# Moving one PSUM copy behind the next exponential in ScalarE's order of an attention loop

## Chip, cores and metric

The kernel runs on one core of a Trainium2 chip. The metric is the device time of one execution in microseconds (us), lower is better. The kernel before has a median of 1714.48 us over 3 runs.

## What is computed

A stack of eight residual layers over x, 16 batches of 128 tokens of 256 numbers each (gated cross-attention and feed-forward blocks with different attention and expert variants). Two of the layers contain a multi-head softmax attention with 16 heads of 16 numbers. Cut to these:

```python
# inside _L0_ffn_ref: self-attention, 4 groups of K and V shared by 4 heads each, causal
scores = jnp.einsum('bghsd,bgtd->bghst', Q, K) / jnp.sqrt(jnp.float32(D_K))
mask = jnp.triu(jnp.full((S, S), -1000000000.0, dtype=scores.dtype), k=1)
attn = jax.nn.softmax(scores + mask, axis=-1)
out = jnp.einsum('bghst,bgtd->bghsd', attn, V)
...
# _L1_xattn_ref: cross-attention, 16 heads, no mask
scores = jnp.einsum('bqhd,bkhd->bhqk', q, k) * scale
attn = jax.nn.softmax(scores, axis=-1)
out = jnp.einsum('bhqk,bkhd->bqhd', attn, v)
```

Everything else (layer norms, mixture-of-experts layers, the other attentions) is not touched.

## The kernel before

The kernel is written with an explicit program for each engine. Each stage is a block: five engine programs that meet at a barrier at its end. Between engines, semaphores say how far each has come, and an engine does its instructions strictly in the order written.

`attention_core` is the stage for both attentions, called once with the tag `l0a` (causal) and once with `l1a`. It runs over 32 steps, h = 0 to 31: step h is batch h // 2 and one half (8) of the heads. The work of one step:

- GpSimd (line 515) makes `KBD`, keys masked by head.
- TensorE, `scores(h)`: lines 535 (mask, only in `l0a`) and 538 write the scores to two PSUM banks, 8 heads by 128 keys, 1024 columns.
- VectorE: `largest(h)` (line 599) takes the negative maximum of each row, `shift(h)` (line 606) adds it and writes `E`.
- ScalarE: the exponential of `E` in place (line 656).
- TensorE, `turn(h)` (line 548): 8 transposes of `E` to PSUM.
- ScalarE, `copy(h)` (line 641): that result to `PT`, a ring of two.
- TensorE, `values(h)` (line 562): 8 products with `V`, into the PSUM bank `OT`; the values carry a column of ones, so `OT` also gets the row sums.

Once in two steps, for batch b:

- ScalarE, `columns(b)` (line 647): copies `OT` from PSUM to `OS`. It needs `values(2b + 1)`.
- TensorE, `turn_rows(b)` (line 574): 4 transposes of `OS` back into PSUM. It needs `columns(b)` and the norm of b-1.
- VectorE, `sums(b)` (line 614) and `norm(b)` (line 619): the reciprocal of the sums and the product with it.

The orders in which the engines take these are written out by hand. TensorE's round h is: `scores(h)`; for odd h of 5 and more `turn_rows((h - 5) // 2)`; `turn(h - 2)`; `values(h - 3)`. Behind `turn_rows(b)`, which is in round 2b + 5, thus stand `turn(2b + 3)`, `values(2b + 2)` and `scores(2b + 6)`. VectorE's round h is `largest(h)`, for even h of 6 and more `sums((h - 6) // 2)`, `shift(h)`, and for those h `norm((h - 6) // 2)`. ScalarE's round is the one that the change edits:

```python
for h in range(STEPS + 4):
    if 2 <= h < STEPS + 2:
        copy(h - 2)
    if h >= 4 and h % 2 == 0:
        columns((h - 4) // 2)
    if h < STEPS:
        # wait for shift(h), then the exponential of step h
```

So before the change `columns(b)` is in round 2b + 4, between `copy(2b + 2)` and the exponential of step 2b + 4.

Of the kernel before, what the change touches and what calls it, by code (L numbers as in the profile page):

```python
# [80 lines left out]
def build(nc, I, out):  # L81
# [20 lines left out]
    with top:  # L102
# [379 lines left out]
        def attention_core(tag, QT, KT, V, AO, groups, causal):  # L482
# [6 lines left out]
            with ExitStack() as c:  # L489
# [16 lines left out]
                STEPS = 2 * B  # L506

                with nc.Block() as block:
                    @block.gpsimd
                    def _(pool):  # L510
                        for h in range(STEPS):
                            b, chunk = h // 2, h % 2
                            if h >= KR:
                                pool.wait_ge(s_s, h - KR + 1)
                            nc.gpsimd.tensor_tensor(  # L515
                                KBD[:, h % KR, :, :],
                                KT[:, chunk, b * S:(b + 1) * S].rearrange("p (o s) -> p o s", o=1)
                                .broadcast_to([P, 4, S]),
                                CONST[:, C_HEAD:C_HEAD + 4].rearrange("p (h o) -> p h o", o=1)
                                .broadcast_to([P, 4, S]),  # L520
                                ALU.mult).then_inc(s_kbd, 1)
# [113 lines left out]
                    @block.scalar  # L635
                    def _(act):
                        def copy(h):
                            act.wait_ge(s_turn, h + 1)
                            if h >= PR:
                                act.wait_ge(s_pv, h - PR + 1)  # L640
                            nc.scalar.copy(PT[:, h % PR, :], TP).then_inc(s_pt, 1)

                        def columns(b):
                            act.wait_ge(s_pv, 2 * b + 2)
                            if b >= 1:
                                act.wait_ge(s_row, b)
                            nc.scalar.copy(OS[:, :], OT).then_inc(s_os, 1)

                        for h in range(STEPS + 4):
                            if 2 <= h < STEPS + 2:  # L650
                                copy(h - 2)
                            if h >= 4 and h % 2 == 0:
                                columns((h - 4) // 2)
                            if h < STEPS:
                                act.wait_ge(s_shift, h + 1)
                                nc.scalar.activation(E[:, h % ER, :], E[:, h % ER, :], ACT.Exp,
                                                     scale=DH ** -0.5).then_inc(s_exp, 1)
# [2841 lines left out]
```

## Time and profile before

| what | value |
|---|---|
| median of 3 runs | 1714.48 us (1714.12 to 1717.33) |
| the profiled execution | 1714.12 us |
| its span | 1712.3 us |
| mean granted TensorE clock | 0.905 |
| TensorE matmul busy | 1391.5 us, 81% of the span |
| VectorE busy | 1154.3 us, 67% |
| ScalarE busy | 937.5 us, 55% |
| GpSimd busy | 756.1 us, 44% |

Busy times of the whole span are averages over stages with different limits. The two attention stages are about an eighth of it. For them the views by stretch and the timeline are to be read.

### The profile page before, as it was taken

The page shows a single profiled execution, that of the slowest core. Times are in us where ns is not written, and L with a number is a line of the kernel's source. Part 1 is how long each engine was busy: PE and PEld are TensorE (multiplying, and loading weights), DVE is VectorE, ACT ScalarE, POOL GpSimd, SP SyncE. Part 2 cuts the span into 40 slices and gives each one's busy share as a digit, 9 for nine tenths or more (in the row PEclk, how much of TensorE's full clock was granted, in tenths as well). Part 3 has the DMA queues.
Part 4 walks back from the last instruction along what each step waited for, and adds up shares of the span by engine and source line. Part 5 has one row for each costly group of instructions (what it writes and reads, how often), then busy time and mean ns, then how long its engine had stood idle before and what let it go on. Part 6 is the DMA issues. An engine that isn't in the chain of part 4 may idle for free. (4 is left out here: it accounts for less than half of the span.)

```text
span 1712.3 us, 31848 instructions
## 1 busy us (share of the span) xinstructions
PE 1391.5 (81%) x10246; PEld 1184.2 (69%) x10246; DVE 1154.3 (67%) x2511; ACT 937.5 (55%) x2046; POOL 756.1 (44%) x797
## 2 busy tenths in 40 slices
PE   2599978999999999879973899999758907463898
PEld 0345565999999999735563899999747803243787
DVE  6457754888878888458866478778543458777554
ACT  4246642877777777457732377777325235364332
POOL 2323102466666666413221078888204800235444
PEclk8799987999999999889995999999979958685999
DMA  4000024456565565220023056666310010011001
GB/s 162 12 1 1 1 66 169 151 191 243 194 227 218 201 234 183 87 77 1 2 87 123 7 180 216 225 207 204 117 29 1 1 54 1 1 32 58 0 13 38
DMA packets 62368, 171.87 MB, mean 100 GB/s; under 512 B 11760, under 2 KB 43248, under 8 KB 53056
## 3 DMA queue, kind: packets, MB, share of 16 engines
q1 hardware_dynamic: 53440, 146.50, 24.7%
q0 software_dynamic: 8832, 24.13, 4.5%
q8 instruction: 55, 0.90, 0.2%
q14 instruction: 41, 0.34, 0.1%
HBM read 152.25 MB, written 18.35 MB: 100 GB/s over the span
## 5 line engine op out<-in xcount | busy, mean ns | idle before, releaser
L1706 POOL TENSOR_TENSOR l0m_e_DL<-l0m_e_DN,l0m_e_DH 128x256 fp32r<-128x256 f32 x184 | 181.9, 994 | 121.5 <-ACT l0m_e_DH L1545 74.9
L1489 PE MATMUL PS<-l0m_e_CH,l0m_e_UH 128*128 128x256 f32 x736 | 210.8, 286 | 2.0 <-DVE l0m_e_CL L1639 2.0
L1489 PE MATMUL PS<-l0m_e_CH,l0m_e_UL 128*128 128x256 f32 x736 | 209.0, 284 | 0.0
L1489 PE MATMUL PS<-l0m_e_CL,l0m_e_UH 128*128 128x256 f32 x736 | 208.9, 284 | 0.0
L1611 DVE TENSOR_TENSOR l0m_e_UL<-l0m_e_U,l0m_e_UH 128x512 fp32r<-128x512 f32 x184 | 149.0, 810 | 10.4 <-ACT l0m_e_UH L1536 10.4
L1489 PEld LDWEIGHTS PS<-l0m_e_CH,l0m_e_UH 128*128 128x128 f32 x736 | 142.0, 193 | 2.2 <-ACT l0m_e_UH L1536 2.2
L1489 PEld LDWEIGHTS PS<-l0m_e_CL,l0m_e_UH 128*128 128x128 f32 x736 | 142.0, 193 | 0.0
L1489 PEld LDWEIGHTS PS<-l0m_e_CH,l0m_e_UL 128*128 128x128 f32 x736 | 142.0, 193 | 0.0
L1623 DVE SCALAR_TENSOR_TENSOR Z<-PS,l0m_e_BU,Z 128x256 f32<-128x256 f32 x184 | 88.7, 482 | 73.4 <-ACT Z L1553 70.9
L1553 ACT ACTIVATE Z<-PS,l0m_e_BU 128x256 f32<-128x256 f32 x184 | 87.6, 476 | 83.3 <-PE PS L1489 83.3
L1536 ACT CAST l0m_e_UH<-l0m_e_U 128x512 fp32r<-128x512 f32 x184 | 113.1, 615 | 0.0
L1489 PE MATMUL PS<-l1m_e_CH,l1m_e_UH 128*128 128x256 f32 x368 | 107.4, 292 | 4.8 <-DVE l1m_e_CL L1639 4.8
L1505 PE MATMUL PS<-l0m_e_DH,l0m_e_HH 128*128 128x256 f32 x368 | 104.8, 285 | 2.8 <-issue 2.2
L1489 PE MATMUL PS<-l1m_e_CL,l1m_e_UH 128*128 128x256 f32 x368 | 104.9, 285 | 0.0
L1489 PE MATMUL PS<-l1m_e_CH,l1m_e_UL 128*128 128x256 f32 x368 | 104.8, 285 | 0.0
L1505 PE MATMUL PS<-l0m_e_DH,l0m_e_HL 128*128 128x256 f32 x368 | 104.7, 285 | 0.0
L1505 PE MATMUL PS<-l0m_e_DL,l0m_e_HH 128*128 128x256 f32 x368 | 104.7, 284 | 0.0
L1634 DVE TENSOR_TENSOR l0m_e_HL<-Z,l0m_e_HH 128x256 fp32r<-128x256 f32 x184 | 96.6, 525 | 0.1
L1706 POOL TENSOR_TENSOR l1m_e_DL<-l1m_e_DN,l1m_e_DH 128x256 fp32r<-128x256 f32 x92 | 86.8, 952 | 15.2 <-ACT l1m_e_DH L1545 12.0
L1611 DVE TENSOR_TENSOR l1m_e_UL<-l1m_e_U,l1m_e_UH 128x512 fp32r<-128x512 f32 x92 | 78.4, 853 | 19.4 <-ACT l1m_e_UH L1536 19.3
L3245 POOL TENSOR_TENSOR Z<-l3f_WI,Z 128x512 f32<-128x512 f32 x32 | 50.7, 1584 | 59.8 <-DVE Z L3341 53.0
L515 POOL TENSOR_TENSOR l0a_KBD<-l0a_KT,CONST 128x512 f32<-128x512 f32 x32 | 33.4, 1046 | 97.9 <-PE PS L538 62.7
(531 smaller groups left out, 4520.6 us busy)
## 6 DMA issues: line engine op xcount, KB each, us to landing
l0m_e_U<-in_l_up SPq DMA_DIRECT2D x23, 2048.0 KB
l0m_e_DN<-in_l_down SPq DMA_DIRECT2D x23, 1024.0 KB, 5.0
l1m_e_U<-in_l_up SPq DMA_DIRECT2D x23, 1024.0 KB, 6.6
l1m_e_DN<-in_l_down SPq DMA_DIRECT2D x23, 512.0 KB, 3.9
CTX<-in_ctx SPq DMA_DIRECT2D x2, 2048.0 KB, 10.5
l1a_GA<-results_by_choice SPq DMA_DIRECT2D x16, 256.0 KB, 5.9
l1m_c_GA<-results_by_choice SPq DMA_DIRECT2D x16, 256.0 KB, 3.0
Z<-in_l_b_rows SPq DMA_DIRECT2D x23, 128.0 KB, 2.6
```

The costliest lines, as they stand in the source:

```text
L515: nc.gpsimd.tensor_tensor(KBD[:, h % KR, :, :], KT[:, chunk, b * S:(b + 1) * S].rearrange("p (o s) -> p o s", o=1) .broadcast_to([P, 4, S] ...
L1489: ins = nc.tensor.matmul(hb(f)[:, a * SLOTS:(a + 1) * SLOTS], w[:, f % RING, k, a, :], x[:, j, k, :], start=(p == 0), stop=(p == len(passe ...
L1505: ins = nc.tensor.matmul(yb(j)[:, r * D:(r + 1) * D], h[:, j % 2, f, r * P:(r + 1) * P], w[:, f % RING, :], start=(f == 0 and r == 0 and p ...
L1536: nc.scalar.copy(UH[:, f % RING, :, :, :], U[:, j % 2, :, :, f * P:(f + 1) * P]).then_inc(s_uh, 1)
L1553: nc.scalar.activation(SG[:, f % RING, :], hb(f)[:, 0:SLOTS], ACT.Silu, **kw).then_inc(s_silu, 1)
L1611: nc.vector.tensor_tensor(UL[:, f % RING, :, :, :], U[:, j % 2, :, :, f * P:(f + 1) * P], UH[:, f % RING, :, :, :].bitcast(F32), ALU.subtr ...
L1623: ins = nc.vector.scalar_tensor_tensor(out=HR[:, f % RING, :], in0=second, scalar=BU[:, j, 1, f:f + 1], in1=SG[:, f % RING, :], op0=ALU.ad ...
L1634: nc.vector.tensor_tensor(HL[:, j % 2, f, :], HR[:, f % RING, :], HH[:, j % 2, f, :].bitcast(F32), ALU.subtract).then_inc(s_hl, 1)
L1706: nc.gpsimd.tensor_tensor(DL[:, f % RING, :], DN[:, j, f, :], DH[:, f % RING, :].bitcast(F32), ALU.subtract).then_inc(s_dl, 1)
L3245: nc.gpsimd.tensor_tensor(HR(u), HA(u), HB(u), ALU.add).then_inc(s_h, 1)
```

## The change

In ScalarE's loop `columns(b)` moves from round 2b + 4, between the copy and the exponential, to the head of round 2b + 5, behind the exponential of step 2b + 4 and ahead of `copy(2b + 3)`. The loop gets one more round. The same instructions are issued, with the same waits; no other engine's program changes. Both attention stages use this code.

```diff
-                        for h in range(STEPS + 4):
+                        for h in range(STEPS + 5):
+                            if h >= 5 and h % 2 == 1:
+                                columns((h - 5) // 2)
                             if 2 <= h < STEPS + 2:
                                 copy(h - 2)
-                            if h >= 4 and h % 2 == 0:
-                                columns((h - 4) // 2)
                             if h < STEPS:
                                 act.wait_ge(s_shift, h + 1)
                                 nc.scalar.activation(E[:, h % ER, :], E[:, h % ER, :], ACT.Exp,
```

## Rows read from the trace of the kernel before

**Rows 1.** The head of the page.

```profile
span 1712.3 us, 31848 instructions
```

**Rows 2.** Busy time by stretch: the attention stages, and the first one's end.

```profile
core 0: us, PE busy (x) PEld busy (x) DVE busy (x) ACT busy (x) POOL busy (x), PEclk, DMA share, GB/s
105.00:218.00 113.00, 107.72 (x1020) 58.72 (x1019) 84.70 (x96) 73.90 (x80) 30.18 (x30) 1.00 0.01 1
765.00:868.00 103.00, 92.38 (x958) 54.86 (x954) 83.59 (x96) 72.62 (x80) 30.32 (x30) 0.99 0.00 1
205.00:212.00 7.00, 5.38 (x66) 3.27 (x58) 4.46 (x6) 5.74 (x7) 0.00 (x0) 1.00 0.00 1
212.00:218.00 6.00, 3.63 (x50) 2.70 (x51) 1.36 (x4) 1.60 (x2) 0.00 (x0) 0.95 0.00 0
218.00:222.00 4.00, 4.00 (x25) 4.00 (x25) 1.71 (x3) 1.17 (x2) 0.00 (x0) 0.64 0.27 70
```

**Rows 3.** Who waited for whom, 105 to 218 us: total us, times, longest.

```profile
ACT l0a_PT L641 <- PE PS L548: 30.7, 29, 1.6
DVE l0a_NM L599 <- PE PS L538: 22.6, 29, 1.8
```

**Rows 4.** Timeline of one pair, first stage: start, duration, engine, line, [idle before].

```profile
148.01 1.13 PE L538 MATMUL PS<-l0a_KBD,l0a_QT 64*128 64x512 f32 x4
149.19 1.22 DVE L599 TENSOR_REDUCE l0a_NM<-PS 128x8 f32<-128x1024 f32 x1 [1.14 <-PE PS L538]
150.50 1.18 DVE L606 TENSOR_TENSOR l0a_E<-PS,l0a_NM 128x1024 f32<-128x1024 f32 x1
151.11 0.59 ACT L647 COPY l0a_OS<-PS 128x512 f32<-128x512 f32 x1
151.19 1.13 PE L538 MATMUL PS<-l0a_KBD,l0a_QT 64*128 64x512 f32 x4
151.71 1.06 ACT L656 ACTIVATE l0a_E<-l0a_E 128x1024 f32<-128x1024 f32 x1
152.25 0.66 PE L574 MATMUL PS<-CONST,l0a_OS 128*128 128x128 f32 x4
154.81 1.13 PE L538 MATMUL PS<-l0a_KBD,l0a_QT 64*128 64x512 f32 x4
155.87 1.09 PE L548 MATMUL PS<-CONST,l0a_E 128*128 128x128 f32 x8
```

**Rows 5.** Timeline of one pair in the second stage.

```profile
803.95 1.13 PE L538 MATMUL PS<-l1a_KBD,l1a_QT 64*128 64x512 f32 x4
806.43 1.18 DVE L606 TENSOR_TENSOR l1a_E<-PS,l1a_NM 128x1024 f32<-128x1024 f32 x1
807.05 0.59 ACT L647 COPY l1a_OS<-PS 128x512 f32<-128x512 f32 x1
807.64 1.06 ACT L656 ACTIVATE l1a_E<-l1a_E 128x1024 f32<-128x1024 f32 x1
808.09 0.63 PE L574 MATMUL PS<-CONST,l1a_OS 128*128 128x128 f32 x4 [0.36 <-DVE Z L619]
810.08 1.13 PE L538 MATMUL PS<-l1a_KBD,l1a_QT 64*128 64x512 f32 x4
```

**Rows 6.** Timeline of the first steps of both stages.

```profile
108.55 1.23 DVE L606 TENSOR_TENSOR l0a_E<-PS,l0a_NM 128x1024 f32<-128x1024 f32 x1
109.81 1.06 ACT L656 ACTIVATE l0a_E<-l0a_E 128x1024 f32<-128x1024 f32 x1 [1.33 <-DVE l0a_E L606]
110.78 0.99 ACT L641 COPY l0a_PT<-PS 128x1024 f32<-128x1024 f32 x1
...
777.35 1.06 ACT L656 ACTIVATE l1a_E<-l1a_E 128x1024 f32<-128x1024 f32 x1
777.40 0.66 PE L574 MATMUL PS<-CONST,l1a_OS 128*128 128x128 f32 x4
```

**Rows 7.** Timeline of the first stage's end, where TensorE waits for the copy.

```profile
211.40 0.59 ACT L647 COPY l0a_OS<-PS 128x512 f32<-128x512 f32 x1
212.04 0.66 PE L574 MATMUL PS<-CONST,l0a_OS 128*128 128x128 f32 x4 [1.03 <-ACT l0a_OS L647]
```

**Rows 8.** Transposes of line 183, 217 to 222 us: ns min/median/max, first and last start.

```profile
L183 PE MATMUL PS<-CONST,l0a_AO x25: 272/421/447, 217.7 to 221.9; 128*128 128x128 f32 x25
```

## Prediction, made before the changed kernel ran

> **What bounds the kernel now.** I read the page first, for the span [rows 1], then the busy time by stretch for the two attention stages, then who waits for whom in them, then the timeline of one pair of steps in each, since the change is only an order within such a pair. The two attention stages fill, but for their first 2 or 3 us, the stretches from 105 to 218 us and from 765 to 868 us. In the first, TensorE is busy 107.72 of 113.00 us; in the second, 92.38 of 103.00 us; ScalarE is busy 73.90 and 72.62 us, so it has room in total [rows 2]. Inside the first stage nobody keeps TensorE waiting: ScalarE waits 30.7 us and VectorE 22.6 us for TensorE [rows 3]. The reader is to see that the bound there is TensorE's own order of work, and that a wait put on TensorE is paid in full unless there is a gap to put it in. Every stage is a block of its own with a barrier behind it, and almost no DMA runs in these stretches [rows 2], so time lost in a stage is time lost in the kernel.
>
> I number the steps by h = 0 to 31 and call H = 2b + 4. The things that happen around `columns(b)` are these, at their times in the middle of the first stage [rows 4]. The scores of step H start on TensorE at 148.01. VectorE's maximum starts at 149.19, 1.18 after them, and its shift of step H runs from 150.50 to 151.68. ScalarE copies `OT` to `OS` (that is `columns(b)`) from 151.11 to 151.70, and the exponential of step H starts at 151.71. TensorE starts the scores of H+1 at 151.19, `turn_rows(b)` at 152.25, and the scores of H+2 at 154.81. So a pair takes 154.81 - 148.01 = 6.80 us. `turn_rows(b)` has no idle time of TensorE in front of it, though `OS` was ready at 151.70.
>
> In the second stage the pair is 810.08 - 803.95 = 6.13 us. `columns(b)` ends at 807.64, the exponential starts at 807.64, and `turn_rows(b)` starts at 808.09 after TensorE idled 0.36 us for VectorE's norm of b-1, not for `OS` [rows 5].
>
> **What the change removes: the wait of the exponential behind the copy.** In the old order the exponential of H stands behind `columns(b)`. In the new order it stands only behind the copy of H-2. It still waits for the shift of H, and that ends at 151.68 and 807.61 in the two examples. Where ScalarE is idle and released by the shift, the exponential starts 0.03 after the shift's end (109.78 to 109.81) [rows 4, 6]. So it would start at 151.71 and 807.64, which is where it starts today. The copy has been hiding exactly under the shift. Nothing is gained. Nor would a sooner exponential help by itself: the turn that reads it starts at 155.87, 3.10 us after it ends (151.71 + 1.06 = 152.77) [rows 4].
>
> **What the change adds: `columns(b)` behind the exponential.** The copy's own inputs have long been there, so it starts as soon as ScalarE is through with the exponential. Back to back, a copy starts 0.97 after the exponential in front of it starts (109.81 to 110.78) [rows 6]. So, for the first stage, 151.71 + 0.97 = 152.68, plus its own 0.59 gives 153.27. When TensorE really waits for `OS`, it starts 0.05 to 0.06 after the copy's end: 211.40 + 0.59 = 211.99 and 212.04 [rows 7]. So `turn_rows(b)` starts at about 153.33 instead of 152.25, a delay of 1.08 us. The copy itself comes 1.57 us later (153.27 against 151.70); TensorE's work ahead of `turn_rows`, the scores of H+1, covers the first 0.49.
>
> Second stage: 807.64 + 0.97 + 0.59 + 0.06 = 809.26 instead of 808.09, a delay of 1.17 us. The norm of b-1, which was the last to come, is then hidden.
>
> **What is queued behind the wait.** Behind `turn_rows(b)` on TensorE stand the turn of H-1, the values of H-2 and the scores of H+2, and none can pass it. From `turn_rows` to the scores of H+2 is 154.81 - 152.25 = 2.56 us now, and stays so. These scores then start the maximum, shift, exponential and copy of the next pair. So the delay does not fade: the new loop is scores to maximum 1.18, to shift 1.31, to the shift's end 1.18, to the exponential 0.03, to the copy 0.97, to its end 0.59, to `turn_rows` 0.06, to the next scores 2.56, in all 7.88 us, which is 6.80 + 1.08. In the second stage the same chain gives 809.26 - 803.95 + (810.08 - 808.09) = 7.30 us, which is 6.13 + 1.17. ScalarE's copy of H-1 waits for the turn of H-1, thus is late by the same amount and stays behind `columns(b)` without touching it. VectorE and GpSimd only wait longer. SyncE has nothing queued here, and no DMA is moved.
>
> **How many pairs.** `columns(b)` moves past an exponential only where there is one at H = 2b + 4, so for b = 0 to 13. For b = 14 and 15 the exponentials are over: the order on ScalarE stays the copy of 30, columns(14), the copy of 31, columns(15). The loop's extra round is empty. That makes 14 pairs in each of the two stages. The first pair of the second stage has no covering wait: the exponential starts at 777.35, so `OS` would be used at 777.35 + 0.97 + 0.59 + 0.06 = 778.97 instead of 777.40, 1.57 us [rows 6].
>
> **Sum.** First stage 14 x 1.08 = 15.1 us. Second stage 1.57 + 13 x 1.17 = 16.8 us. Together +31.9 us. The profiled execution took 1714.12 us, its span 1712.3 and 1.8 us around it; 1714.12 + 31.9 = 1746.0 us. The median of the runs is 1714.48, 0.36 above it, well inside what a measurement can tell.
>
> **Bounds.** The spacing from exponential to copy is the one term with room. If the copy had to wait for the full end of the exponential, it is 1.06 instead of 0.97, and 28 x 0.09 = +2.5 us. If it overlapped it by twice as much, 28 x 0.09 = -2.5 us. The row is a copy of the same source memory right behind the same exponential, so I take it. TensorE's start after the copy is 0.05 or 0.06, so 0.3 us in all. The stretches after the stages run at a clock that depends on how the stage ended (0.95 at 212 to 218 us, 0.64 at 218 to 222 us) [rows 2]; a shift of it is worth some 2 us either way, estimated from the 4 us at 0.64. Together 1741 to 1751 us for this case.
>
> **The rivals.**
>
> *The clock drops.* TensorE now runs without a gap at the upper level of its clock (granted 1.00, 2.4 GHz); the new loop gives it a gap of 1.1 us in every pair, a share of 6.80 / 7.88 = 0.86. Against a drop: at 205 to 212 us it was busy 5.38 of 7.00 us, a share of 0.77, at a granted 1.00. For it: after 3.63 of 6.00 us the clock went to 0.64 [rows 2], and there a transpose took 421 ns at the median where 272 is the shortest [rows 8]. From the first to the last affected pair there are 13 pair lengths in each stage, 13 x (6.80 + 6.13) = 168 us. If a tenth of that ran at the lower level (1.2 GHz), that part of TensorE's work would take about twice as long, +17 us, so 1763 us; a drop in every pair would cost far more.
> The Trainium skill, "TensorE: Matmul & The Clock Gate", section "A second HAM failure mode: psum-queue depth-cycling", speaks against this change: short idle times between groups of matmuls, if frequent, can make the clock swing between its levels. By that rule the time would be this rival's; the 0.77 share at a granted 1.00 in this trace does not bear it out.
>
> *The cover is gone.* If the scores of H+1 themselves came late, the whole 1.57 us of each copy's delay would be paid: 28 x 1.57 = 44 us, 1758 us. Against it: those scores wait for the shift of H-1, which is a whole step old.
>
> *The exponential comes sooner after all.* If the shift ran faster once ScalarE no longer reads PSUM beside it, or if the copy had really been holding the exponential, each stall would shrink by up to the copy's 0.59: 28 x 0.59 = 16.5 us less, 1729 us. Against it: the shift beside the copy takes 1.18 us, and one with no copy beside it 1.23 [rows 4, 6].
>
> *Hidden anyway.* The change does nothing to the time if TensorE comes to `turn_rows` 1.57 us or more after `OS` is ready now. It comes 0.55 us after. 1714 us.
>
> *The other side: faster.* If TensorE's turn of step H were what waits for the exponential, moving it out from behind the copy would pay 0.59 us in each of the 28 pairs: 1714.1 - 16.5 = 1698 us. It decides from the point at which the turn starts less than 0.1 us after the exponential's end; the row shows 3.10 us.
>
> **How the numbers follow.** The main case 0.83; the clock drops 0.05; the cover gone 0.04; the exponential sooner 0.03; hidden 0.02; faster 0.03. Faster or slower begins at 0.2% (3.4 us), about what a measurement of this kernel can tell from no change. Slower 0.95, same 0.02, faster 0.03. The main case alone spans 1741 to 1751. The range takes it in whole and a part of its slower neighbours: 1740 to 1756 us, which leaves out nearly all the rivals.
>
> **What would show it.** In the profile after: the first attention stage is longer by 15 us and the second by 17 us, everything between and after keeps its length. Pairs of 7.88 and 7.30 us. Exponentials of even steps still 0.03 after the shift, the copy to `OS` 0.97 after them, `turn_rows` 0.05 to 0.06 after its end, and TensorE idle about 1.1 us in front of it, put down to ScalarE's `OS`. The last two copies where they were. Granted clock 1.00 in both stages. I am wrong if an even step's exponential starts less than 2.4 us after its maximum starts (2.52 now), if the turn behind it picks up the time, or if the granted clock in the stages falls below 0.98.

## Result and profile after

The changed kernel's median is 1744.48 us over 4 runs (1739.75 to 1750.98); the kernel before had 1714.3 us over 4 (1711.09 to 1717.33) beside it. The ratio is 1.0179, with a 95% interval of 1.0154 to 1.0204. That is some 30 us slower; forecast were 32. The profiled execution took 1746.42 us.

The head of the page of the changed kernel: the number of instructions is the same, the span is 32.3 us longer than [rows 1].

```profile
span 1744.6 us, 31848 instructions
```

Busy time of the changed kernel by stretch (columns as in [rows 2]). The first stretch holds the first attention stage, as the one of 105 to 218 us does in the kernel before. The second begins some 4 us into the second stage and runs on some 6 us behind its end, so its busy times are not to be compared with those of 765 to 868 us:

```profile
105.00:233.00 128.00, 109.57 (x1022) 58.72 (x1022) 84.73 (x96) 72.27 (x80) 31.31 (x31) 1.00 0.00 1
780.00:902.00 122.00, 94.92 (x988) 58.51 (x985) 83.56 (x99) 73.98 (x84) 28.39 (x28) 1.00 0.00 1
```

The first stage now takes 15 us more room for about the same busy time of every engine (TensorE 109.57 against 107.72 us, ScalarE 72.27 against 73.90). So no work was added: the time is waiting. The granted clock of the stretch is 1.00, the upper level, before and after.

Who waited for whom in the changed kernel, 105 to 233 us (total us, times, longest), to be read against [rows 3]:

```profile
ACT l0a_PT L641 <- PE PS L548: 40.9, 30, 1.6
DVE l0a_NM L599 <- PE PS L538: 36.1, 29, 2.2
PE PS L574 <- ACT l0a_OS L647: 15.3, 16, 1.0
ACT l0a_E L656 <- DVE l0a_E L606: 13.5, 18, 4.3
```

ScalarE waits 10.2 us more for TensorE, VectorE 13.5 us more, and TensorE itself waits 15.3 us for `OS`. Two of those 16 waits, 1.0 and 0.7 us at the stage's end, were there before. This is a reading trap: the longest rows point at TensorE as the culprit, and it is a waiting engine too. The row to follow is the shorter one in which TensorE waits for ScalarE. The last row is the 0.49 us that ScalarE now waits for the shift in each pair: 13.5 us, and 6.5 before.

Timeline of one pair of the changed kernel, first stage, against [rows 4]:

```profile
146.51 1.13 PE L538 MATMUL PS<-l0a_KBD,l0a_QT 64*128 64x512 f32 x4
147.68 1.23 DVE L599 TENSOR_REDUCE l0a_NM<-PS 128x8 f32<-128x1024 f32 x1 [2.17 <-PE PS L538]
148.99 1.18 DVE L606 TENSOR_TENSOR l0a_E<-PS,l0a_NM 128x1024 f32<-128x1024 f32 x1
149.69 1.13 PE L538 MATMUL PS<-l0a_KBD,l0a_QT 64*128 64x512 f32 x4
150.20 1.06 ACT L656 ACTIVATE l0a_E<-l0a_E 128x1024 f32<-128x1024 f32 x1 [0.49 <-DVE l0a_E L606]
151.16 0.57 ACT L647 COPY l0a_OS<-PS 128x512 f32<-128x512 f32 x1
151.78 0.66 PE L574 MATMUL PS<-CONST,l0a_OS 128*128 128x128 f32 x4 [0.97 <-ACT l0a_OS L647]
154.34 1.13 PE L538 MATMUL PS<-l0a_KBD,l0a_QT 64*128 64x512 f32 x4
```

From the scores' start to the exponential's start it is 150.20 - 146.51 = 3.69 us, and it was 151.71 - 148.01 = 3.70. The exponential gained nothing; ScalarE idles 0.49 us where the copy used to be. The copy now begins 0.96 us after the exponential, `turn_rows` 0.05 after the copy's end, and TensorE shows an idle 0.97 us in front of it. The pair takes 154.34 - 146.51 = 7.83 us; the next one, to 162.18, 7.84. That is 1.04 us more than the 6.80 of before, and the idle time is 0.97. The other 0.07 us is an overlap that is lost: before, `turn_rows` started at 152.25, which is 0.07 ahead of the modelled end of the scores in front of it, 151.19 + 1.13 = 152.32 [rows 4].

The same in the second stage of the changed kernel, against [rows 5]:

```profile
792.70 1.13 PE L538 MATMUL PS<-l1a_KBD,l1a_QT 64*128 64x512 f32 x4
796.39 1.06 ACT L656 ACTIVATE l1a_E<-l1a_E 128x1024 f32<-128x1024 f32 x1 [0.49 <-DVE l1a_E L606]
797.35 0.57 ACT L647 COPY l1a_OS<-PS 128x512 f32<-128x512 f32 x1
797.97 0.66 PE L574 MATMUL PS<-CONST,l1a_OS 128*128 128x128 f32 x4 [1.50 <-ACT l1a_OS L647]
799.99 1.13 PE L538 MATMUL PS<-l1a_KBD,l1a_QT 64*128 64x512 f32 x4
```

The pair takes 7.29 us, and the wait of `turn_rows` is now put down to `OS` instead of VectorE's norm. Of its 1.50 us, 0.36 were there before as the wait for the norm; 1.14 us are new.

How long the stages are as a whole can be read from the first and the last start of `turn_rows` (line 574). Of the kernel before, first and second stage:

```profile
L574 PE MATMUL PS<-CONST,l0a_OS x64: 272/273/331, 118.3 to 216.4; 128*128 128x128 f32 x64
L574 PE MATMUL PS<-CONST,l1a_OS x64: 272/273/332, 777.4 to 866.9; 128*128 128x128 f32 x64
```

and of the changed kernel:

```profile
L574 PE MATMUL PS<-CONST,l0a_OS x64: 272/273/331, 120.4 to 232.1; 128*128 128x128 f32 x64
L574 PE MATMUL PS<-CONST,l1a_OS x64: 272/273/331, 790.7 to 895.3; 128*128 128x128 f32 x64
```

98.1 us became 111.7, and 89.5 became 104.6: +13.6 and +15.1 us over the 13 affected gaps from pair to pair, 1.05 and 1.16 us each (to the rounding of these starts). To this comes the delay of the very first pair, which these differences don't hold. In the second stage of the changed kernel it is this one, against [rows 6]:

```profile
789.09 1.06 ACT L656 ACTIVATE l1a_E<-l1a_E 128x1024 f32<-128x1024 f32 x1 [0.49 <-DVE l1a_E L606]
790.67 0.66 PE L574 MATMUL PS<-CONST,l1a_OS 128*128 128x128 f32 x4 [1.50 <-ACT l1a_OS L647]
```

From the exponential's start to `turn_rows` it is 790.67 - 789.09 = 1.58 us, where it was 777.40 - 777.35 = 0.05: +1.53 us, and 1.57 was forecast. In the first stage the same step went from 0.55 to 1.58 us, +1.03. The two stages together are thus 13.6 + 1.03 + 15.1 + 1.53 = 31.3 us longer in the profiled executions.

Outside them, from the first stage's last `turn_rows` to the second stage's first, it was 777.4 - 216.4 = 561.0 us and is 790.7 - 232.1 = 558.6. The latter holds the 1.5 us of the first pair, so the rest became 3.9 us shorter. Behind the second stage, 1712.3 - 866.9 = 845.4 us became 1744.6 - 895.3 = 849.3, 3.9 us longer. There is no edit in these stretches, and in the kernels of the first two experiments below, which don't differ there either, the last one takes 1721.6 - 880.6 = 841.0 and 1724.4 - 882.7 = 841.7 us. So a single pair of spans tells the cost of the change only to some us; the stages' own lengths tell it to tenths.

### The profile page after: what moved, and what is told of

The parts are those of the page before. It is cut to its first block and busy times, and to the rows that moved or that the text cites. A ratio compares the mean times of both kernels' runs of the same rounds, so it can differ in the third digit from the quotient of the medians.

```text
span 1744.6 us, 31848 instructions
## 1 busy us (share of the span) xinstructions
PE 1391.7 (80%) x10246; PEld 1183.6 (68%) x10246; DVE 1152.3 (66%) x2511; ACT 935.2 (54%) x2046; POOL 755.8 (43%) x797
## 3 DMA queue, kind: packets, MB, share of 16 engines
HBM read 152.25 MB, written 18.35 MB: 98 GB/s over the span
## 5 line engine op out<-in xcount | busy, mean ns | idle before, releaser
L1706 POOL TENSOR_TENSOR l1m_e_DL<-l1m_e_DN,l1m_e_DH 128x256 fp32r<-128x256 f32 x92 | 84.9, 932 | 17.2 <-ACT l1m_e_DH L1545 13.5
L515 POOL TENSOR_TENSOR l1a_KBD<-CTX,CONST 128x512 f32<-128x512 f32 x32 | 33.1, 1039 | 110.2 <-PE PS L538 67.6
```

Of the source, the lines that this page charges most:

```text
L515: nc.gpsimd.tensor_tensor(KBD[:, h % KR, :, :], KT[:, chunk, b * S:(b + 1) * S].rearrange("p (o s) -> p o s", o=1) .broadcast_to([P, 4, S] ...
L1706: nc.gpsimd.tensor_tensor(DL[:, f % RING, :], DN[:, j, f, :], DH[:, f % RING, :].bitcast(F32), ALU.subtract).then_inc(s_dl, 1)
```

## Experiments

Each ratio is against runs of the kernel before on the same chip, with a 95% interval.

**New order in the first stage only, and in the second only.**

```diff
+                        late = causal          # the other kernel: not causal
+                        for h in range(STEPS + 5):
+                            if late and h >= 5 and h % 2 == 1:
+                                columns((h - 5) // 2)
                             if 2 <= h < STEPS + 2:
                                 copy(h - 2)
-                            if h >= 4 and h % 2 == 0:
+                            if not late and 4 <= h < STEPS + 4 and h % 2 == 0:
                                 columns((h - 4) // 2)
```

> The new order in the first attention stage only. Theory (the late copy to OS is paid in full in front of turn_rows, pair by pair, and nothing else moves): pairs of 7.84 us in the first stage and 6.13 in the second, +14 x 1.04 = 14.6 us, 1729 us, a ratio of 1.0085. Rival (the loss comes from the clock or from what stands between the stages): the two stages' shares don't add up to the 30 us of the whole change.

> The new order in the second attention stage only. Theory: pairs of 6.80 us and 7.30 us, 1.57 + 13 x 1.17 = +16.8 us, 1731 us, a ratio of 1.0098; together with the kernel that has it in the first stage only this makes the whole change. Rival (clock, or time between the stages): no such sum.

Measured: 1.0090 (1.0061 to 1.0120) for the first only, 1.0100 (1.0069 to 1.0132) for the second only. The two parts make 1.9%, the whole 1.79%, the same within the intervals. The first and last start of `turn_rows`, in the kernel with the new order in the first stage only:

```profile
L574 PE MATMUL PS<-CONST,l0a_OS x64: 272/273/331, 119.6 to 231.2; 128*128 128x128 f32 x64
L574 PE MATMUL PS<-CONST,l1a_OS x64: 272/273/328, 791.2 to 880.6; 128*128 128x128 f32 x64
```

and in the one with it in the second only:

```profile
L574 PE MATMUL PS<-CONST,l0a_OS x64: 272/273/331, 118.6 to 216.7; 128*128 128x128 f32 x64
L574 PE MATMUL PS<-CONST,l1a_OS x64: 272/273/332, 778.1 to 882.7; 128*128 128x128 f32 x64
```

111.6 and 89.4 us, then 98.1 and 104.6 us: each stage has, to 0.1 us, the length that it has in the kernel whose order it shares, so the cost is inside each stage and does not depend on the other.

**Half the dose.** The even exponentials as two halves, with the copy to `OS` between them.

```diff
+                            split = 4 <= h < STEPS and h % 2 == 0
+                            if split:
+                                act.wait_ge(s_shift, h + 1)
+                                nc.scalar.activation(E[:, h % ER, 0:BANK], ...)
+                            if h >= 4 and h % 2 == 0:
+                                columns((h - 4) // 2)
+                            if split:
+                                nc.scalar.activation(E[:, h % ER, BANK:], ...).then_inc(s_exp, 1)
-                            if h < STEPS:
+                            if h < STEPS and not split:
```

> Half the dose: the exponential of the steps 4, 6, ... 30 is issued as two halves of 512 columns, and the copy to OS stands between them. A half takes about 1.06 - 0.42 = 0.64 us (0.42 is what 512 columns more cost a copy), 0.54 from start to start. Theory (TensorE pays exactly what OS is late beyond its cover): stalls of 0.54 + 0.57 + 0.06 - 0.54 = 0.63 us per pair in the first stage and 0.72 in the second (1.12 in its first pair), pairs of 7.43 and 6.85 us, 8.8 + 10.5 = +19.3 us, 1734 us, ratio 1.0113. Rival (an exponential between the two costs the same whatever its length): 1744 us. Rival (a threshold, nothing is paid at half): 1714 us.

Measured: 1.0121 (1.0092 to 1.0150), where 1.0113 was expected; a no-cost case (1.000) and a full one (1.0179) both lie outside the interval. Timeline of that kernel, first stage, then second:

```profile
147.09 1.18 DVE L606 TENSOR_TENSOR l0a_E<-PS,l0a_NM 128x1024 f32<-128x1024 f32 x1
148.30 0.63 ACT L655 ACTIVATE l0a_E<-l0a_E 128x512 f32<-128x512 f32 x1 [0.49 <-DVE l0a_E L606]
148.84 0.57 ACT L647 COPY l0a_OS<-PS 128x512 f32<-128x512 f32 x1
149.46 0.66 PE L574 MATMUL PS<-CONST,l0a_OS 128*128 128x128 f32 x4 [0.54 <-ACT l0a_OS L647]
154.50 1.18 DVE L606 TENSOR_TENSOR l0a_E<-PS,l0a_NM 128x1024 f32<-128x1024 f32 x1
...
811.84 1.18 DVE L606 TENSOR_TENSOR l1a_E<-PS,l1a_NM 128x1024 f32<-128x1024 f32 x1
814.21 0.66 PE L574 MATMUL PS<-CONST,l1a_OS 128*128 128x128 f32 x4 [1.08 <-ACT l1a_OS L647]
818.71 1.18 DVE L606 TENSOR_TENSOR l1a_E<-PS,l1a_NM 128x1024 f32<-128x1024 f32 x1
```

Pairs, from one even shift to the next: 154.50 - 147.09 = 7.41 us (7.43 expected) and 818.71 - 811.84 = 6.87 us (6.85 expected). With half an exponential in front, 0.54 us instead of 0.96, the idle time in front of `turn_rows` falls from 0.97 to 0.54 us and from 1.50 to 1.08. The pairs are 0.43 us shorter than in the changed kernel in both stages. TensorE pays, one for one, what `OS` is late beyond its cover.

**The copy to OS even earlier, the exponential later.**

```diff
                         for h in range(STEPS + 4):
+                            if h >= 4 and h % 2 == 0:
+                                columns((h - 4) // 2)
                             if 2 <= h < STEPS + 2:
                                 copy(h - 2)
-                            if h >= 4 and h % 2 == 0:
-                                columns((h - 4) // 2)
```

> In ScalarE's round the copy to OS goes ahead of the copy to PT, in the old round 2b + 4: OS is then ready sooner, and the exponential of even steps starts about 0.5 us later (it now waits for the values, the copy to OS and the copy to PT). Theory (the exponential has 3.1 us of slack, only a late OS costs): pairs of 6.80 and 6.13 us as before, 1714 us, ratio 1.000. Rival (the exponential's place on ScalarE counts): 28 x 0.5 = +14 us, 1728 us, ratio 1.008.

Measured: 1.0007 (0.9991 to 1.0024), no difference. Timeline of that kernel, first stage:

```profile
148.69 1.13 PE L538 MATMUL PS<-l0a_KBD,l0a_QT 64*128 64x512 f32 x4
151.47 0.58 ACT L647 COPY l0a_OS<-PS 128x512 f32<-128x512 f32 x1 [1.65 <-PE PS L562]
151.95 1.02 ACT L641 COPY l0a_PT<-PS 128x1024 f32<-128x1024 f32 x1
152.86 1.07 ACT L656 ACTIVATE l0a_E<-l0a_E 128x1024 f32<-128x1024 f32 x1
152.93 0.66 PE L574 MATMUL PS<-CONST,l0a_OS 128*128 128x128 f32 x4
```

The exponential starts 152.86 - 148.69 = 4.17 us after the scores, 0.47 us later than the 3.70 of before, and it costs nothing: the pairs stay at 6.80 and 6.13 us. So it is not the exponential's place that matters. As its reader doesn't notice one that is later, one that comes sooner couldn't have helped either.

**TensorE's order adapted: turn_rows behind the turn,** once in the changed kernel, once in the kernel before.

```diff
-                            if h >= 5 and h % 2 == 1:
-                                turn_rows((h - 5) // 2)
                             if 2 <= h < STEPS + 2:
                                 turn(h - 2)
+                            if h >= 5 and h % 2 == 1:
+                                turn_rows((h - 5) // 2)
```

> The changed kernel, with turn_rows(b) on TensorE moved behind the turn of 2b + 3 (and still ahead of the values of 2b + 2). OS is as late as in the changed kernel, but a turn of 1.0 us now covers it. Theory: the chain scores to OS in use 5.28 us, then turn_rows 0.50, values 0.56 and the mask product 0.53: pairs of 6.87 us in the first stage, and without the mask 6.34 us in the second: 14 x 0.07 + 14 x 0.21 = +4 us, 1718 us, ratio 1.002. Rival (the late copy costs through ScalarE's own order, wherever TensorE uses it): 1744 us, ratio 1.018.

Measured in the changed kernel: 1.0031 (1.0006 to 1.0056), where 1.002 was expected and the rival had 1.018. `OS` is as late as in the changed kernel, and the loss is all but gone. Its timeline, first stage, then second:

```profile
146.88 0.57 ACT L647 COPY l0a_OS<-PS 128x512 f32<-128x512 f32 x1
147.50 0.66 PE L574 MATMUL PS<-CONST,l0a_OS 128*128 128x128 f32 x4
148.09 0.63 PE L562 MATMUL PS<-l0a_PT,l0a_V 128*17 128x128 f32 x16
154.47 0.66 PE L574 MATMUL PS<-CONST,l0a_OS 128*128 128x128 f32 x4
...
812.14 1.18 DVE L606 TENSOR_TENSOR l1a_E<-PS,l1a_NM 128x1024 f32<-128x1024 f32 x1
814.93 0.66 PE L574 MATMUL PS<-CONST,l1a_OS 128*128 128x128 f32 x4 [0.48 <-ACT l1a_OS L647]
818.56 1.18 DVE L606 TENSOR_TENSOR l1a_E<-PS,l1a_NM 128x1024 f32<-128x1024 f32 x1
```

Pairs of 154.47 - 147.50 = 6.97 us and 818.56 - 812.14 = 6.42 us. Expected were 6.87 and 6.34. The missed term is the step from `turn_rows` to the values, 0.59 us (147.50 to 148.09), for which 0.50 had been taken from `turn_rows` to the turn behind it.

> The kernel before, with turn_rows(b) on TensorE moved behind the turn of 2b + 3. Theory (only what TensorE waits for in front of turn_rows counts): nothing in the first stage's pairs (6.80 us, TensorE has no gap there), and in the second stage the 0.36 us wait for VectorE's norm goes, pairs of 5.74 to 5.77 us, 13 x 0.37 = -4.8 us, and about 0.5 us at the end of each stage, where the turn of 31 no longer stands behind the late OS: 1708 to 1709 us, ratio 0.9967. Rival (another wait takes its place, VectorE's order being next): 1714 us.

Measured in the kernel before: 0.9960 (0.9945 to 0.9975), a median of 1703.25 us over 12 runs against 1711.8 over 17 (the two medians by themselves give 0.9950, inside the interval). This is the version that beats both kernels. Timeline of its second stage:

```profile
811.02 0.41 DVE L619 TENSOR_TENSOR Z<-PS,l1a_RD 128x256 f32<-128x256 f32 x1
811.14 1.09 PE L548 MATMUL PS<-CONST,l1a_E 128*128 128x128 f32 x8
812.08 0.60 PE L574 MATMUL PS<-CONST,l1a_OS 128*128 128x128 f32 x4
817.80 0.60 PE L574 MATMUL PS<-CONST,l1a_OS 128*128 128x128 f32 x4
```

The norm ends at 811.43 and `turn_rows` starts at 812.08 with no idle time: the turn in between covers the wait of 0.36 us [rows 5]. Pairs of 5.72 us, where 5.74 to 5.77 was expected, against 6.13. No other wait took its place. The ends of the stages gained more than the 0.5 us that was expected: in the first stage, whose pairs stay at 6.80 us, the last scores start at 205.35 and the last `turn_rows` at 214.65, 9.30 us, where it was 216.01 - 205.60 = 10.41, so 1.1 us less.

## Why the prediction was right

- **TensorE's order is the bound, and every wait put on it is paid.** Shown: busy times about the same, a new wait of TensorE for `OS` of 0.97 us in each of the 14 pairs (1.14 us in the second stage beyond the norm's old wait), and pairs longer by 1.04 and 1.16 us. The experiment with TensorE's order shows the same from the other side: `OS` as late as here costs 0.3% where a turn stands in front of its reader.
- **The exponential gains nothing.** Shown: 3.69 against 3.70 us after the scores. Making it 0.47 us later costs nothing either.
- **Size of the stall.** Predicted 1.08 and 1.17 us; the starts of `turn_rows` give 1.05 and 1.16 us. The chain from the exponential to `turn_rows` was put at 0.97 + 0.59 + 0.06 = 1.62 us and measures 0.96 + 0.57 + 0.05 = 1.58. In the first stage that is the small excess. In the second most of it is made up again: from `turn_rows` to the next scores it is now 799.99 - 797.97 = 2.02 us, which the prediction kept at 810.08 - 808.09 = 1.99.
- **The idle time in front of `turn_rows`.** Forecast as about 1.1 us in both stages. It is 0.97 us in the first and 1.50 us in the second, as the profile's idle time leaves out the lost overlap of 0.07 us in the one and takes in the norm's old 0.36 us in the other.
- **The delay doesn't fade.** Shown by the constant pairs and by the half dose, which scales with the length of what stands in front.
- **14 pairs in each stage, the last two untouched.** In the changed kernel the copies of b = 14 and 15 lead to the same waits as before, 1.03 and 0.71 us (1.03 and 0.70).
- **The sum.** 31.9 us forecast; the two stages are 31.3 us longer in the profiled executions, the measured medians differ by 30.2 us, the profiled spans by 32.3 us. The forecast of 1746.0 us lies inside the runs (1739.75 to 1750.98).
- **Everything outside keeps its length.** Only within 4 us, shorter between the stages and longer behind them. The two nearly cancel here, so it is in part luck that the span comes so close to the forecast. For the stages' own lengths it isn't.
- **Rivals.** The clock did not drop: 1.00 in both stages with an idle time of 1.0 and 1.5 us in each pair. The Trainium skill ("TensorE: Matmul & The Clock Gate", "A second HAM failure mode: psum-queue depth-cycling") tells of a kernel in which frequent short idle times between groups of matmuls made the clock swing; that was not borne out at these gaps. The cover was there, since the stall is 1.05 us and not 1.57. The shift beside the copy to `OS` is no slower than the same shift without it: 1.18 us in both kernels. (The prediction held it against an odd step's shift of 1.23 us, which is 1.23 in both kernels; and in both the copy to `PT` still runs beside the even one.)

## What to carry to other kernels

In a hand-written order, an instruction whose reader is next on the bounding engine goes ahead of one whose reader has slack, even where the latter is the bigger and seems the more urgent. The slack of each is its reader's start minus its end, as far as something else holds the reader: here 0.5 us for the copy to `OS` and 3.1 us for the exponential. Moving one producer asks for its consumer's place to be looked at again: the same late copy cost 1.8% in one order of TensorE and 0.3% in another. And a wait that is short but sits in every round on the engine with the least idle time (0.36 us for the norm) is worth a move of the waiting step behind one that is ready.

## Not expected of the hardware

A PSUM to SBUF copy of 128x512 took 0.59 us right behind a copy that also read PSUM, and 0.57 us right behind the exponential, which reads SBUF, in 14 of 16 cases of each stage. What makes the difference is not shown.
